# A graph network's second edge loop: GpSimd waits for a chunk's gathered rows before it goes on

## The edit

At the end of each chunk's gathers GpSimd waits for the chunk's four piece semaphores, with two new counters for their targets, and once more for `m_buf`, which has its value since before the loop.

```diff
                         g.indirect_dma_start(yg_s[:, u, t, :], None, y_tab,
                                              bass.IndirectOffsetOnAxis(ap=v3(idx1, 2)[:, u, t:t + 1], axis=0)).then_inc(m_g[u][k], 16)
+                pool.wait_ge(m_buf, 4)
+                for k, (s0, n) in enumerate(PIECES):
+                    pool.wait_ge(m_g[u][k], rows4 if n == 4 else rows3)
                 pool.reg_add(slot_free, slot_free, 1)
 
+            rows4 = counter(pool, "rows4", 64)
+            rows3 = counter(pool, "rows3", 48)
             gather_edges(0)
             gather_edges(1)
             pool.reg_add(landed, landed, 16)
+            pool.reg_add(rows4, rows4, 64)
+            pool.reg_add(rows3, rows3, 48)
             gather_edges(0)
             gather_edges(1)
             with pool.Fori(0, n1):
                 pool.reg_add(landed, landed, 16)
+                pool.reg_add(rows4, rows4, 64)
+                pool.reg_add(rows3, rows3, 48)
                 gather_edges(0)
                 gather_edges(1)
```

## The computation

```python
src_f, dst_f = (edge_index[0, :E], edge_index[1, :E])     # E: half of the edges
src_b, dst_b = (edge_index[0, E:], edge_index[1, E:])
# _directional_msg, once for each half with its own W1, b1, W2, b2:
x_j = x[src]
m = jnp.concatenate([x_j, edge_attr, req_e], axis=-1)
h = jax.nn.relu(m @ W1 + b1) @ W2 + b2
return jax.ops.segment_sum(h, dst, num_segments=n_nodes)
...
h = (1.0 + eps) * x_self + h_in + h_out
return jax.nn.relu(h @ Wu + bu)
```

## Where the time went without the edit

| | |
|---|---|
| time, median of 3 (us) | 3176.77 |
| the profiled execution's own time (us) | 3162.31 |
| its span (us) | 3160.2 |
| granted TensorE clock, mean, share of full | 0.707 |
| busy: TensorE / VectorE / ScalarE / GpSimd | 54% / 47% / 17% / 56% |
| L624, the gathers of the second edge loop, count and busy (us) | 784, 809.0 |
| L1506, VectorE's sum of gathered rows and PSUM, count and busy (us) | 224, 135.0 |
| mean busy share of the 16 DMA engines by gathers, whole span | 17.7% |

### Profiler output for the unedited kernel

The page is one execution under the profiler, slowest core; times in us unless marked ns, Lnnn a source line. Parts: engine busy times, 40 slices in busy tenths (PEclk is TensorE's granted clock), DMA queues, the critical chain, the costliest instruction groups (busy, mean ns, idle before and its releaser), DMA issues.

```text
span 3160.2 us, 36566 instructions
## 1 busy us (share of the span) xinstructions
PE 1700.4 (54%) x9440; PEld 1295.6 (41%) x9441; DVE 1499.9 (47%) x3221; ACT 533.0 (17%) x1401; POOL 1781.6 (56%) x1689
## 2 busy tenths in 40 slices
PE   0524555555545555555554785565555655555555
PEld 0414444444444444444443563343333433334333
DVE  2724455445445544544545795344344443434343
ACT  0511111111111111111111332111111111111111
POOL 1145556556566565565564111666666666776765
PEclk9856666666666666666666897766776677667766
DMA  3422222222222222222221011111111111111111
GB/s 104 141 69 65 73 74 79 74 76 75 76 79 72 75 79 74 73 80 74 74 76 39 15 36 39 52 53 52 54 51 54 54 53 53 53 55 52 54 52 45
DMA packets 161867, 203.93 MB, mean 65 GB/s; under 512 B 77391, under 2 KB 121819, under 8 KB 161711
## 3 DMA queue, kind: packets, MB, share of 16 engines
q0 software_dynamic: 65888, 162.90, 17.7%
q1 hardware_dynamic: 92046, 39.37, 4.8%
q10 hardware_dynamic: 3908, 1.38, 0.2%
HBM read 184.85 MB, written 25.06 MB: 66 GB/s over the span
## 4 chain that ended last, share of the span: by engine, by line
issue 27%; DVE 20%; PE 15%; another core or an unknown queue 14%; POOL 13%; DMA 5%; DVEq 2%; ACT 2%; SPq 1%; POOLq 0%; ACTq 0%
POOL arena L624 13%; DVE arena L1320 4%; PE ps L955 3%; DVE arena L1329 3%; PE ps L965 3%; PE ps L1114 2%; DMA kv_tab<-arena 2%; PE ps L1102 2%; DVE arena L1371 2%; SPq L347 1%; PE ps L1001 1%; PE ps L1067 1%; DVE arena L1416 1%; DVE arena L1362 1%
## 5 line engine op out<-in xcount | busy, mean ns | idle before, releaser
L577 POOL DMA_INDIRECT arena<-kv_tab,arena x850 | 905.8, 1066 | 617.6 <-DMA arena<-i 373.5
L624 POOL DMA_INDIRECT arena<-y_tab,arena x784 | 809.0, 1032 | 381.7 <-issue 229.9
L965 PE MATMUL ps<-arena 128*128 x2550 | 279.4, 283 | 444.6 <-ACT arena L735 347.1
L1114 PE MATMUL ps<-arena 128*128 128x128 f32 x1568 | 315.8, 348 | 254.5 <-issue 224.7
L1114 PEld LDWEIGHTS ps<-arena 128*128 128x128 f32 x1568 | 280.5, 252 | 417.6 <-issue 366.4
L965 PEld LDWEIGHTS ps<-arena 128*128 128x128 bf16 x2550 | 231.2, 129 | 504.1 <-ACT arena L735 371.1
L955 PE MATMUL ps<-ident,arena 128*128 128x128 f32 x850 | 217.5, 411 | 297.9 <-DVE arena L1320 283.3
L1506 DVE TENSOR_TENSOR arena<-ps,arena 128x512 f32<-128x512 f32 x224 | 135.0, 621 | 416.9 <-DMA arena<-y_tab,arena 240.0
L1102 PE MATMUL ps<-w1blk,eaT 113*128 x456 | 280.1, 701 | 35.8 <-issue 33.4
L955 PEld LDWEIGHTS ps<-ident,arena 128*128 128x128 f32 x850 | 148.9, 211 | 346.9 <-DVE arena L1320 291.8
L844 ACT ACTIVATE arena<-arena 128x512 f32<-128x512 f32 x224 | 125.0, 573 | 907.8 <-DVE arena L1506 779.7
(11 more groups left out here) (241 smaller groups left out, 2082.2 us busy)
## 6 DMA issues: line engine op xcount, KB each, us to landing
arena<-kv_tab,arena POOLq DMA_INDIRECT x850
arena<-y_tab,arena POOLq DMA_INDIRECT x784
eat<-ea SPq DMA_DIRECT2D x59, 112.0 KB
ea<-in_edge_attr_dram SPq DMA_DIRECT2D x2, 3125.0 KB, 22.3
kv_tab<-arena SPq DMA_DIRECT2D x10, 625.0 KB
y_tab<-arena SPq DMA_DIRECT2D x20, 312.5 KB
out_dram<-arena SPq DMA_DIRECT2D x56, 64.0 KB
xs<-in_x_dram SPq DMA_DIRECT2D x1, 3125.0 KB
```

What stands on the lines that cost most here:

```text
L577: g.indirect_dma_start(kv_s[:, u, t, :], None, kv_tab, bass.IndirectOffsetOnAxis(ap=v3(idx, 2)[:, u, t:t + 1], axis=0)).then_inc(l_g[u][k] ...
L624: g.indirect_dma_start(yg_s[:, u, t, :], None, y_tab, bass.IndirectOffsetOnAxis(ap=v3(idx1, 2)[:, u, t:t + 1], axis=0)).then_inc(m_g[u][k] ...
L965: last = mm(bank(x_)[:, t * D:(t + 1) * D], st_s[:, x_, t * P:(t + 1) * P], qsp[:, ds(tile + part * D, D)], start=(part == 0), stop=(part ...
L1114: last = mm(bank(6 + u)[:, 0:W], yg_s[:, u, t, :], hot1_s[:, u, t, :], start=(t == 0), stop=(t == G1 - 1))
```

## A guess before measuring

GpSimd's gathers were taken to bound the second edge loop; 46 us at inner boundaries plus 23 at turns, less 5 to 10 absorbed, gave about 62 on 3176.77: 3239 us, range 3185 to 3290.

## On the chip

About level: a run takes 0.36% more time than it did.

| | before | after |
|---|---|---|
| time, median of 37 runs each (us) | 3180.07 (3164.51 to 3211.49) | 3191.33 (3184.84 to 3201.45) |
| ratio, with its 95% interval | | 1.0036 (1.0025 to 1.0048) |
| the profiled execution's own time, its span (us) | 3162.31, 3160.2 | 3198.0, 3196.2 |
| second edge loop, first to last gather's start (us) | 1166.8 | 1192.8 |

The kernel became 0.36% slower, some 11 us, where 62 had been forecast. The two profiled executions lie at opposite ends of their kernels' times, so they differ by 36 us, 26 of which lie in the second edge loop.

A forecast was written before the change was run, and what follows sets the result against it.

The forecast's parts named there:

- GpSimd sets the pace, and every wait lies on its path: Second edge loop: 784 gathers 1.25 us apart set the pace, other engines follow; a wait is added to GpSimd's queue 56 times.
- The wait exposes 1.35 us of landing and 0.3 of restart, 1.65 us: End of each chunk's gathers: last rows land 1.35 us after GpSimd is done; semaphore, waits and counters add 0.3 us.
- 28 inner boundaries, 46 us: Between the two chunks of each loop pass: some 1.65 us added at each of 28 boundaries, 46 us.
- At the turn of the loop the same comes ahead of the 4.1 us, half of it taken, 23 us: At 28 loop turns: the wait precedes the 4.1 us gap; draining may overlap what fills it, so half counted, 23 us.
- The gathers waited for a buffer 9 times, 33.3 us, and 5 to 10 us of the waits are absorbed there: Gathers waiting for a buffer (PE L1114), 9 times, 33.3 us: 5 to 10 us of the added waits are absorbed there.
- The opposite case: Loop turns and long gathers: if gathers in flight slow them, draining saves 150 us against 92 of waits, about 3120; faster 0.08.

## Looking back

### Why the forecast of 62 us was right in direction and five times too large

The main cause: GpSimd sets the pace of the loop, each added wait costs it 2.2 us, and 56 of them would cost 125 us; but before the change GpSimd already stood still at 31 of the 55 boundaries between chunks, some 4 us each, and those holds, as they are called here, disappear when it pauses at each boundary. With a second such wait per chunk, after 7 of its 14 gathers, where nothing was left to get back, the kernel took 125 us more than with the change; the change itself costs 11 us (ratio 1.0036, 1.0025 to 1.0048), so about 114 us came back. The trace before agrees: its 55 boundaries take 119 us more than the usual 0.30 us each.

In a hold GpSimd waits for a buffer, that is, for TensorE's signal `m_agg` that a chunk is summed. 30 of the 31 gaps over 1 us end 0.80 to 0.82 us after that signal, and the signal is late: in the trace before 35 of 53 come more than 1 us, up to 18.6 us, after the matmul that gives them; after the change all 31 that can be compared come within 0.5 us.

The sum by the two profiled executions, over the loop's 784 gathers. A pass of the loop holds two chunks; the boundary between them is called the inner one, the one between two passes the turn. The loop is taken from the first to the last gather's start:

| | before | after | difference (us) |
|---|---|---|---|
| 55 boundary gaps, all | 135.2 | 143.1 | +7.9 |
| of these, 28 inner ones | 38.1 | 69.7 | +31.6 |
| of these, 27 between pairs (turns of the loop) | 97.1 | 73.4 | -23.7 |
| gathers, busy | 809.6 | 823.5 | +13.9 |
| other gaps | 222.9 | 227.1 | +4.2 |
| loop | 1166.8 | 1192.8 | +26.0 |

- *GpSimd sets the pace, and every wait lies on its path.* Right: the extra waits after 7 gathers came through whole, 125 us for 56.
- *The wait exposes 1.35 us of landing and 0.3 of restart, 1.65 us.* The landing is right, the restart was too small: gaps went from 0.30 to 2.50 us, 2.2 more. That leaves some 0.85 us for what hid under gathers before (0.3 estimated).
- *28 inner boundaries, 46 us.* Traced 31.6: 7 of these boundaries had gaps over 1 us before, too.
- *At the turn of the loop the same comes ahead of the 4.1 us, half of it taken, 23 us.* This is the step that failed, sign included: the turns lost 23.7 us. The gap of 4.1 us was read as a cost of the turn, to which a wait adds. It is a wait for a buffer, and it wanders: in the trace before three turns cost 0.3 us while holds of 4.1 to 6.1 us stood at the inner boundaries right behind them, and one of 4.38 us stood between the two pairs of chunks ahead of the loop, where no branch is. With the wait at the inner boundary alone, 16 of 27 turns cost 0.3 us; with it at the turn alone, where the hold mostly stood already, the kernel took 0.9967 of the time before (0.9945 to 0.9989). The timeline of several passes would have shown it: one pass was taken for all 28.
- *The gathers waited for a buffer 9 times, 33.3 us, and 5 to 10 us of the waits are absorbed there.* Far too small, and the same error: these 9 are the waits whose matmul the profile found. 25 of the 27 that it calls "remote", 94.8 us, end on the same signal. With the half of the turns the forecast let some 30 us be absorbed; it was about 114.
- *The opposite case: holds and long gathers come from gathers in flight, and draining shortens both.* Half right. The holds shrank, though not from 4 us to 1: a drained boundary itself takes 2.5 to 2.8. The long gathers did not: they grew from 2.14 to 2.40 us on average, 56 each, which is the 14 us of longer busy time. What makes them long is VectorE's one-hot compare, one per chunk: before, 55 of 56 long gathers start while it runs or less than 0.1 us ahead of it, after all 56 start while it runs, and each of them ends 0.81 to 0.87 us after the compare, for instance the gather of 2605.87 to 2608.31 after this one (to 2607.49):

```profile
2605.47 2.02 DVE L1501 TENSOR_TENSOR arena<-iota_row,arena 128x1792 f32<-128x1792 f32 x1
```

The Trainium skill (SBUF — State Buffer, section Who interferes with whom) says that a VectorE instruction with two inputs in SBUF contends with a GpSimd instruction that reads SBUF. The trace agrees: a gather, which reads its row numbers there, takes 0.95 us away from the compare and 2.4 when it starts just behind the compare's start.

Is it the rows, or only the pause? With no wait for rows, and a 2.1 us fill behind each chunk's gathers instead, all boundaries took 2.99 us, the holds were gone as well, and the ratio was 1.0051 (1.003 to 1.0073). With a 0.95 us fill the boundaries summed to 114 us instead of 135, and the kernel became faster than the one before, 0.99 (0.9853 to 0.9946), although 32 of 48 signals were still more than 1 us late. So it is the pause that takes the holds away; waiting for the rows is a longer pause than is needed.

Two things stay open. It is shown that the holds are waits for TensorE's late signals, in stretches where its instructions follow one another slowly, and that pauses of 2.5 to 3 us remove both; it is not shown what makes TensorE slow and its signals late there. Records of transfer issues come late in these stretches too (by more than 1 us in the case below), so the recording of the profile may have a part in it; no run tests that. And the loop grew by 26 us in the one pair of traces, while the medians differ by 11: both profiled executions of the kernel before (3162 and 3167 us) lie at the fast end of its times, and no trace of a slow one is there to compare.

### What to carry to other kernels

Before pricing a wait on the engine that sets the pace, add up the idle time that it already has at such places over all passes, not over one: a forced pause may replace a hold instead of adding to it. Find out which signal ends that idle time, also where the profile names no instruction for it: a wait for a buffer can be absorbed, a fixed cost can't. Price the wait by itself with a kernel that has it twice. If it turns out that the pause is what helps, look for the shortest one: here 1.8 us between chunks gained 1% where 2.5 to 3 us lost 0.4 to 0.5%.

### What the runs showed of the hardware

- Where 28 gathers ran back to back, TensorE's and VectorE's instructions thinned out towards the end of the pass (one TensorE instruction in 0.7 to 1.4 us), TensorE's although it waited for no semaphore that the profile shows. TensorE's updates of `m_agg` came up to 18.6 us after their matmul, and GpSimd stood for about 4 us until one came. With gaps of 2.4 us or more after every 14 gathers none of this was seen; with gaps of 1.8 us the updates were still late (up to 18.5 us), and 13 boundaries kept a gap of 2.6 to 3.1 us.
- A gather issued while VectorE's compare of 128x1792 (2.0 us, both inputs in SBUF) runs ends 0.81 to 0.87 us after the compare: 2.14 us long on average before, 2.40 after, against 0.95 for others.
- In such a stretch the records of the transfer issues are late: in the kernel before, the packets of a row-number load ran at 2624.5 to 2625.5 us, while the record of its issue stands at 2626.82. The order of records of different engines can't be relied on to 2 us there.
- The time of the kernel before spreads over 47 us in 37 runs (3164.51 to 3211.49), that of the changed one over 17 (3184.84 to 3201.45). In the traces the boundary gaps run from 0.3 to 8.8 us before and from 2.4 to 2.8 after; that this makes the times alike is not shown.
